# A perceiver kernel's opening: setup of the first attention stage spread over all engines

### Which function is being tuned?

```python
xn = _ln(x, ln1_s, ln1_b)                 # 128 x 32 x 128
cn = _ln(context, lnc_s, lnc_b)           # 128 x 257 x 128
q = xn @ Wq                               # 16 heads of 64
k, v = jnp.split(cn @ Wkv, 2, axis=-1)
k = concatenate((null_kv[0], k)); v = concatenate((null_kv[1], v))   # per head
sim = einsum('bhid,bhjd->bhij', q * 16 ** -0.5, k)
attn = softmax(where(mask, sim, -max), axis=-1)
out = einsum('bhij,bhjd->bhid', attn, v) @ Wo
return _ln(out, lno_s, lno_b)
```

### What does the change do?

The loads are issued in the order in which they are used, on five semaphores of their own, the constants after the weights; VectorE and GpSimd no longer wait for the constants at the start. VectorE centres the value weights first and then makes the bias sums. GpSimd scales and centres the key weights and clears the null rows. ScalarE makes the mask's bias and copies both sets of head products out of PSUM. TensorE does the two sets of head products first, in separate banks, then the small products, and the last keys' values at the end. VectorE waits for the staged values only before it first writes their banks.

```diff
+    wv_centred, wk_centred = a["G"][:, 0:8, :], a["G"][:, 8:16, :]
...
-    for name, dst in (("lnc_b", cb_row), ("lnc_s", cs_row)):
-        k.loads.append((k.stage_no, dst, k.dram["L0_xattn_" + name].partition_broadcast(P)))
-    k.loads.append((k.stage_no, last_rows, k.dram["ctx_last"]))
-    for name, dst in (("wkT", a["wkT"]), ("wvT", a["wvT"]), ("wo", a["wo"]), ("wqT", a["wqT"]), ("cols", a["cols"]),
-                      ("mask", mask)):
-        k.loads.append((k.stage_no, dst, k.dram["L0_xattn_" + name]))
-    for name, dst in (("lno_s", a["xs_row"]), ("lno_b", a["xb_row"])):
-        k.loads.append((k.stage_no, dst, k.dram["L0_xattn_" + name].partition_broadcast(P)))
+    wv_in, wk_in, wo_in, last_in, scale_in = (k.plain_sig(f"L0_xattn_{n}_in").sem for n in ("wv", "wk", "wo", "last", "scale"))
+
+    def whole(name):
+        return k.dram["L0_xattn_" + name]
+
+    def on_all_rows(name):
+        return k.dram["L0_xattn_" + name].partition_broadcast(P)
+
+    def first_loads(sp, const_in):
+        sp.dma_start(cs_row, on_all_rows("lnc_s")).then_inc(wv_in, 16)
+        sp.dma_start(a["wvT"], whole("wvT")).then_inc(wv_in, 16)
+        sp.dma_start(cb_row, on_all_rows("lnc_b")).then_inc(wk_in, 16)
+        sp.dma_start(a["wkT"], whole("wkT")).then_inc(wk_in, 16)
+        sp.dma_start(a["wo"], whole("wo")).then_inc(wo_in, 16)
+        sp.dma_start(a["wqT"], whole("wqT")).then_inc(wo_in, 16)
+        sp.dma_start(k.const[:, :], k.dram["const"]).then_inc(const_in, 16)
+        sp.dma_start(last_rows, k.dram["ctx_last"]).then_inc(last_in, 16)
+        sp.dma_start(a["cols"], whole("cols")).then_inc(last_in, 16)
+        sp.dma_start(mask[:, :], whole("mask")).then_inc(last_in, 16)
+        sp.dma_start(a["xs_row"], on_all_rows("lno_s")).then_inc(scale_in, 16)
+        sp.dma_start(a["xb_row"], on_all_rows("lno_b")).then_inc(scale_in, 16)
+
+    k.first_loads = first_loads
...
+    U_out, null_out, row_out, zl_out = k.bank[0][:, 0:16], k.bank[1][0:32, :], k.bank[2][:, 0:P], k.bank[3][:, 0:P]
+    values_out = k.psum[:, 3:7, :]
+
+    def product_of(first_bank, n):
+        return k.psum[:, first_bank + 2 * n:first_bank + 2 * n + 2, :].rearrange("p a (c m) -> p a c m", m=P)
+
+    def of_heads(t, n):
+        return t.rearrange("p (a c o) m -> p o a c m", o=2, a=2)[:, n]
...
+        pool.memset(a["mask_low"], -1e30)
+        pool.memset(zk_flat[:, 0:512], 0.0).then_inc(cleared.sem, 1)
+        pool.wait_ge(wv_in, 32)
+        pool.wait_ge(wk_in, 32)
+        pool.tensor_tensor(a["scaled"], a["wkT"], bc(cs_row, 1, 8), ALU.mult).then_inc(keys_scaled.sem, 1)
+        pool.wait_ge(keys_scaled.sem, keys_scaled.at(1))
+        pool.tensor_tensor(wk_centred, a["scaled"], bc(a["scaled"][:, :, P - 1], 2, P), ALU.subtract
+                           ).then_inc(keys_ready.sem, 1)
         pool.wait_ge(last_step.sem, last_step.at(2))
         pool.tensor_tensor(k.vareps[:, :], k.meanvar[:, 1:2], k.ln_eps6[:, :], ALU.add).then_inc(last_step.sem, 1)
         pool.wait_ge(last_step.sem, last_step.at(3))
         power(k.rstd[:, :], k.vareps[:, :]).then_inc(last_step.sem, 1)
+        pool.wait_ge(k.const_in, 16)
         plan.run(pool, one)
...
-        def per_head(left, right):
+        def per_head(first_bank, left, right):
...
+        pe.wait_ge(wo_in, 32)
         pe.wait_ge(setup_ready.sem, setup_ready.at(1))
-        per_head(a["wvT"], a["wo"]).then_inc(setup_written.sem, 1)
+        per_head(0, wv_centred, a["wo"]).then_inc(setup_written.sem, 1)
+        pe.wait_ge(keys_ready.sem, keys_ready.at(1))
+        per_head(4, a["wqT"], wk_centred).then_inc(setup_written.sem, 1)
+        pe.wait_ge(heads_kept.sem, heads_kept.at(1))
+        pe.wait_ge(setup_ready.sem, setup_ready.at(2))
         for c in range(8):
-            pe.matmul(T[0][:, 0:16], a["wqT"][:, c, :], rhsU[:, c, :], start=(c == 0), stop=(c == 7))
+            pe.matmul(U_out, a["wqT"][:, c, :], rhsU[:, c, :], start=(c == 0), stop=(c == 7))
         for j in range(4):
             for t in range(4):
-                pe.matmul(T[1][0:32, j * P:(j + 1) * P], nl[:, 2 * t + j // 2, j % 2, :], a["wo"][:, 2 * t + j // 2, :],
+                pe.matmul(null_out[:, j * P:(j + 1) * P], nl[:, 2 * t + j // 2, j % 2, :], a["wo"][:, 2 * t + j // 2, :],
                           start=(t == 0), stop=(t == 3), skip_group_check=True)
         for c in range(8):
-            mm = pe.matmul(PV[:, 0:P], vb_rep[:, c, :], a["wo"][:, c, :], start=(c == 0), stop=(c == 7))
+            mm = pe.matmul(row_out, vb_rep[:, c, :], a["wo"][:, c, :], start=(c == 0), stop=(c == 7))
         mm.then_inc(setup_written.sem, 1)
         pe.wait_ge(last_step.sem, last_step.at(6))
-        pe.transpose(M[:, 0:P], zl, ident).then_inc(last_step.sem, 1)
-        pe.wait_ge(setup_ready.sem, setup_ready.at(2))
-        per_head(a["wqT"], a["wkT"]).then_inc(setup_written.sem, 1)
+        pe.transpose(zl_out, zl, ident).then_inc(last_step.sem, 1)
         pe.wait_ge(setup_ready.sem, setup_ready.at(3))
+        pe.wait_ge(heads_kept.sem, heads_kept.at(2))
         for t in range(4):
-            mm = pe.matmul(S[:, t, :], a["zlT"][:, :], a["N"][:, 4 * t:4 * t + 4, :].rearrange("p h c -> p (h c)"), start=True,
-                           stop=True)
+            mm = pe.matmul(values_out[:, t, :], a["zlT"][:, :], a["N"][:, 4 * t:4 * t + 4, :].rearrange("p h c -> p (h c)"),
+                           start=True, stop=True)
         mm.then_inc(values_written.sem, 1)
         plan.run(pe, one)
...
+        act.wait_ge(last_in, 48)
+        act.wait_ge(cleared.sem, cleared.at(1))
+        act.activation(bias[:, :], mask[:, :], ACT.Identity, scale=1e30, bias=a["mask_low"]).then_inc(bias_ready.sem, 1)
+        act.wait_ge(setup_written.sem, setup_written.at(1))
+        for n in range(2):
+            ins = act.activation(of_heads(a["N"], n), product_of(0, n), ACT.Copy)
+        ins.then_inc(heads_kept.sem, 1)
+        act.wait_ge(setup_written.sem, setup_written.at(2))
+        for n in range(2):
+            ins = act.activation(of_heads(a["G"], n), product_of(4, n), ACT.Copy, scale=0.25)
+        ins.then_inc(heads_kept.sem, 1)
         act.wait_ge(values_written.sem, values_written.at(1))
-        act.activation(zn_all[:, 0:1024].rearrange("p (t c) -> p t c", t=2), S[:, 0:2, :], ACT.Copy)
-        act.activation(zn_all[:, 1024:2048].rearrange("p (t c) -> p t c", t=2), S[:, 2:4, :], ACT.Copy
+        act.activation(zn_all[:, 0:1024].rearrange("p (t c) -> p t c", t=2), values_out[:, 0:2, :], ACT.Copy)
+        act.activation(zn_all[:, 1024:2048].rearrange("p (t c) -> p t c", t=2), values_out[:, 2:4, :], ACT.Copy
                        ).then_inc(staged.sem, 1)
         plan.run(act, one)
...
+            if t.i is None and t.o == 0 and b == 0 and n == 0:
+                dve.wait_ge(staged.sem, staged.at(1))
             dve.tensor_copy(S[:, 2 * n:2 * n + 2, KEYS], a["ns"][:, u:u + 2]).then_inc(null_set.sem, 1)
...
+        dve.wait_ge(wv_in, 32)
+        first(dve.tensor_tensor(wv_centred, a["wvT"], bc(cs_row, 1, 8), ALU.mult))
+        first(dve.tensor_copy(a["last8"], wv_centred[:, :, P - 1]))
+        dve.tensor_tensor(wv_centred, wv_centred, bc(a["last8"], 2, P), ALU.subtract).then_inc(setup_ready.sem, 1)
+        dve.wait_ge(wk_in, 32)
+        for src, dst in (("wkT", "kb"), ("wvT", "vb")):
+            first(dve.tensor_tensor(setup, a[src], bc(cb_row, 1, 8), ALU.mult))
+            first(dve.tensor_reduce(a[dst], setup, X_AXIS, ALU.add))
+        dve.wait_ge(last_in, 48)
         dve.bn_stats(k.stat[:, :], last_rows).then_inc(last_step.sem, 1)
         dve.wait_ge(last_step.sem, last_step.at(1))
         dve.memset(k.carrier[:, :], 0.0)
         dve.bn_aggr(k.meanvar[:, :], k.stat[:, :]).then_inc(last_step.sem, 1)
-        for src, dst in (("wkT", "kb"), ("wvT", "vb")):
-            first(dve.tensor_tensor(setup, a[src], bc(cb_row, 1, 8), ALU.mult))
-            first(dve.tensor_reduce(a[dst], setup, X_AXIS, ALU.add))
-        for w in (a["wvT"], a["wkT"]):
-            first(dve.tensor_tensor(w, w, bc(cs_row, 1, 8), ALU.mult))
-            first(dve.tensor_copy(a["last8"], w[:, :, P - 1]))
-            first(dve.tensor_tensor(w, w, bc(a["last8"], 2, P), ALU.subtract))
+        dve.wait_ge(k.const_in, 16)
         dve.tensor_copy(vb_rep, bc(a["vb"], 2, P))
         first(dve.tensor_scalar(a["kb"], a["kb"], col["null_key"], -1.0, ALU.subtract, ALU.mult))
+        first(dve.tensor_scalar(a["nvb"], a["vb"], col["null_value"], -1.0, ALU.subtract, ALU.mult))
         dve.tensor_tensor(rhsU, bc(a["kb"], 2, 16), k.c("pair_head").rearrange("p (c h) -> p c h", c=8), ALU.mult)
-        first(dve.tensor_scalar(a["nvb"], a["vb"], col["null_value"], -1.0, ALU.subtract, ALU.mult))
-        first(dve.memset(zk_flat[:, 0:512], 0.0))
+        dve.wait_ge(cleared.sem, cleared.at(1))
         for t in range(4):
             ins = dve.tensor_tensor(nl[:, 2 * t:2 * t + 2, :, 16 + 4 * t:20 + 4 * t],
```

(50 more changed lines are left out.)

### What did one profiled run look like?

One profiled execution on the slowest core, in us unless ns is written; L12 is line 12 of the kernel. 1 busy time (PEld: TensorE's weight loads), 2 busy tenths in 40 slices (PEclk: granted clock), 3 DMA queues, 4 the chain that ended last, 5 costly groups with the idle time before them and its releaser, 6 DMA issues.

```text
span 5167.2 us, 141323 instructions
## 1 busy us (share of the span) xinstructions
PE 4622.0 (89%) x50169; PEld 3665.1 (71%) x50169; DVE 3170.0 (61%) x9513; ACT 2153.5 (42%) x5339; POOL 1854.0 (36%) x2796
## 2 busy tenths in 40 slices
PE   6999999989999999895929999777999998988999
PEld 4777777779957777674717777665577777876776
DVE  5777777756546666465426665774466657874443
ACT  2444444422224444341305555342255555543333
POOL 3555555511013333345053443880034434430000
PEclk9999999999989999996969999898899998988999
DMA  1000000040001000000221110002211100006665
GB/s 71 18 18 18 18 17 18 18 140 2 1 17 31 31 29 29 1 0 30 76 55 34 33 33 25 0 0 55 57 34 33 33 25 1 0 0 128 142 145 133
DMA packets 112438, 199.72 MB, mean 39 GB/s; under 512 B 13315, under 2 KB 54659, under 8 KB 111259
## 3 DMA queue, kind: packets, MB, share of 16 engines
q1 hardware_dynamic: 108147, 188.67, 14.1%
q0 software_dynamic: 4096, 8.40, 0.6%
HBM read 183.29 MB, written 18.97 MB: 39 GB/s over the span
## 4 chain that ended last, share of the span: by engine, by line
PE 75%; DVE 9%; issue 6%; ACT 4%; POOL 4%; DMA 1%; POOLq 1%; DVEq 0%; ACTq 0%; SPq 0%
PE psum_banks L561 6%; PE psum_banks L3099 6%; PE psum_banks L3108 5%; PE psum_banks L566 5%; PE psum_banks L626 4%; PE psum_banks L670 4%; PE psum_banks L677 3%; PE psum_banks L1646 3%; PE psum_banks L630 3%; PE psum_banks L1681 2%; PE psum_banks L2127 2%; PE psum_banks L2794 2%; PE psum_banks L1622 2%; ACT scratch L1764 1%; PE psum_banks L2114 1%
## 5 line engine op out<-in xcount | busy, mean ns | idle before, releaser
L793 DVE TENSOR_REDUCE scratch<-psum_banks 128x2 f32<-128x514 f32 x768 | 531.6, 692 | 402.0 <-PE psum_banks L561 397.9
L712 ACT ACTIVATE scratch<-psum_banks 128x512 f32<-128x512 f32 x768 | 458.7, 597 | 490.6 <-PE psum_banks L571 478.1
L566 PE MATMUL psum_banks<-scratch 32*128 32x128 f32 x6144 | 637.8, 309 | 8.1 <-ACT scratch L712 6.1
L561 PE MATMUL psum_banks<-scratch 32*128 32x257 f32 x3072 | 571.8, 437 | 50.8 <-DVE scratch L794 50.8
L566 PEld LDWEIGHTS psum_banks<-scratch 32*128 32x128 f32 x6144 | 475.2, 185 | 17.3 <-ACT scratch L712 8.6
L3108 PEld LDWEIGHTS psum_banks<-w_L_ffn_down,scratch 128*128 128x128 f32 (+1 forms) x2560 | 335.8, 193 | 156.3 <-issue 127.3
L561 PEld LDWEIGHTS psum_banks<-scratch 32*128 32x128 f32 x3072 | 253.7, 187 | 270.9 <-issue 172.2
L3099 PE MATMUL psum_banks<-scratch,w_L_ffn_up 128*128 128x512 f32 (+1 forms) x752 | 383.7, 605 | 7.5 <-DVE scratch L3286 7.5
L3286 DVE TENSOR_TENSOR scratch<-scratch 128x512 f32<-128x512 f32 x304 | 210.3, 692 | 267.6 <-ACT scratch L3152 233.3
L3152 ACT ACTIVATE scratch<-psum_banks 128x512 f32<-128x512 f32 x320 | 190.8, 597 | 432.2 <-PE psum_banks L3099 430.9
L3108 PE MATMUL psum_banks<-w_L_ffn_down,scratch 128*128 128x128 f32 (+1 forms) x2560 | 343.0, 278 | 9.6 <-DVE scratch L3286 9.6
(11 more groups left out here) (496 smaller groups left out, 12238.8 us busy)
## 6 DMA issues: line engine op xcount, KB each, us to landing
scratch<-route_T SPq DMA_DIRECT2D x136, 512.0 KB, 7.2
scratch<-in_ctx SPq DMA_DIRECT2D x99, 514.0 KB, 3.6
scratch<-in_ctx_rows SPq DMA_DIRECT2D x130, 128.0 KB, 2.1
scratch<-route_T SPq DMA_DIRECT2D x8, 1024.0 KB, 9.0
expert_rows<-in_ctx SPq DMA_DIRECT2D x10, 512.0 KB, 16.3
scratch<-expert_rows SPq DMA_DIRECT2D x16, 192.0 KB, 2.7
expert_out<-scratch SPq DMA_DIRECT2D x16, 192.0 KB, 2.1
w_L_ffn_up<-in_L_ffn_up SPq DMA_DIRECT2D x1, 2992.0 KB
```

Of the source, the lines that this page charges most:

```text
L561: return pe.matmul(S[:, g % 2, :], qbd[q, t.odd, (s // 2) * P:(s // 2 + 1) * P], kT_of[q, t.odd, s // 2, :], start=True, stop=True)
L566: return pe.matmul(W[:, g % 2, c * P:(c + 1) * P], kT_of[q, t.odd, b, c * P:(c + 1) * P], qbd[q, t.odd, b * P:(b + 1) * P], start=True, st ...
L712: act.activation(pT[:, b % 2, 2 * h:2 * h + 2].rearrange("p t c q -> p t (c q)"), W, ACT.Exp).then_inc(exp_ready.sem, 1)
L793: dve.tensor_reduce(parts[:, r.t.odd, 2 * h:2 * h + 2, 0, b], S, X_AXIS, ALU.max, negate=True)
```

### How long did it take before?

| What | Value |
|---|---|
| time, median of 3 runs | 5175.02 us (5172.45 to 5175.79) |
| profiled execution, its own time | 5168.97 us |
| its span in the profile | 5167.2 us |
| mean granted TensorE clock | 0.947 |
| busy share of TensorE, VectorE, ScalarE, GpSimd | 89%, 61%, 42%, 36% |
| share of the chain that ended last: TensorE, VectorE | 75%, 9% |

### What was predicted before the run?

One chain of waits bounds the first 51 us; the first tile starts at about 31 instead of 51.05 us, 20 us saved, less 1 us for last keys' values not hidden: 5156 us, range 5150 to 5163.

### Faster or slower?

New time over old: 0.996, so close to no change.

The kernel took 5155.75 us (median; 5153.28 to 5159.2) beside 5175.64 us (5172.45 to 5176.85) for the kernel before: a ratio of 0.996, 95% interval 0.995 to 0.997, so 19.9 us less. The profiled execution was the one of 5155.75 us, with a span of 5154.0 us and a mean granted clock of 0.946; busy shares of TensorE, VectorE, ScalarE and GpSimd are 90%, 61%, 42% and 36%, and the chain that ended last is 75% TensorE and 9% VectorE, as before. These averages don't show the change, so the opening is read row by row.

A forecast was written before the change was run, and what follows sets the result against it.

The forecast's parts named there:

- the norm at 31 us: End of the opening: VectorE takes the first tile at about 31 us instead of 51.05 us, 20 us saved.
- That the opening bounds the first 51 us, and time off it comes off the total: First 51 us: no engine is full, one chain of waits through loads, VectorE, TensorE and VectorE again sets the time.
- VectorE starts at about 11 us: Front of the opening: with signalled load groups VectorE needs only the value weights, starting at about 11 instead of 14.73 us.
- TensorE starts near 14 us and VectorE's sums end near 21 us: After VectorE's three passes (2.7 us) TensorE starts, before at 28.18 us; bias sums and null rows run beside its products.
- GpSimd ends its passes at 17 to 20 us and the key products end near 22 us: GpSimd's two 1024-element passes, each about twice 2.1 us by one reading, begin near 12 us; key products take 2.06 to 3.77 us.
- The three small product groups take 7.5 us: TensorE after the key products: 7.5 us as before, ending near 29.5 us; four VectorE copies (1.4 us) follow.
- The last keys' values run beside the first tile's norm: After the small products: 3.70 us on TensorE and 2 us of copies mostly hidden, 1 us taken off for the rest.
- Head products and their copies off VectorE's path: Opening: first head products (3.77 us) end near 18 us; the head copies are ScalarE's, off the chain.
- GpSimd and VectorE holding each other up, for some 6 us: Way to fail in the opening: with slow first products and a values-store stall, about 5170 us, within the noise.
- slow first products: Way to fail: TensorE's first products stay at the slow rate all opening; with the other two ways, about 5170 us.

### Why was the prediction right in its total and wrong in its sum?

The forecast was 5156 us, and 5155.75 us was measured, 19.9 us below the kernel before. The main cause is a shorter opening: in two traces of each kernel the first tile's first weighted sums begin 13.9 to 16.7 us earlier, and the second stage's first norm, where the first stage is over, 13.0 to 16.7 us. Behind that both kernels take the same time, 4098.2 and 4101.1 us before, 4098.0 and 4101.4 us after.

Along the chain of waits in the first trace of each kernel, the first tile's norm comes 14.55 us earlier: VectorE's start gives 3.8 us, the first head products off the chain 3.8 us, the key products and the copies behind the small products 3.4 us, and the last keys' values 7.1 us; the small products take back 3.3 us and VectorE's own work ahead of them 0.2 us.

The forecast put all 20 us into the opening, with the norm at 31 us; it came at 36.50 us, and at 34.90 us in a second trace. That the total still came out is luck: the opening gave 4 to 5.5 us less than forecast, and the timed medians 3 to 6 us more than the traced openings, for which the forecast had no term.

- *That the opening bounds the first 51 us, and time off it comes off the total:* right. The 13.85 us that the first trace pair shows at the first weighted sums were 13.0 us at the second stage's first norm (1069.01 to 1056.05 us) and 13.2 us in the spans.
- *VectorE starts at about 11 us:* right, 10.93 us. That this takes as much off the opening is not borne out by itself: with only the loads and the start changed, VectorE and TensorE began 4.1 us earlier, but the small products stretched from 7.5 to 11.5 us, the norm began at 50.88 us, and the second stage no earlier than before. Yet that kernel's timed median was 7.3 us lower (5169.89 beside 5177.19 us; ratio 0.9989, 0.998 to 0.9999). From it to the changed kernel the medians fall by 13.4 to 14.1 us, and the second stage's first norm comes 14.0 to 16.6 us earlier. So what the traced openings lack of the 19.9 us seems to come with the loads and the start; no trace shows where it lies.
- *TensorE starts near 14 us and VectorE's sums end near 21 us:* too early, at 15.79 and 24.4 us. The forecast asked what GpSimd loses to VectorE, and left out of its sum what VectorE loses to GpSimd. VectorE's 8-column copy took 2.19 us and ended at 14.38 us, 0.03 us behind GpSimd's first pass (11.61 to 14.35 us); its first bias product took 2.92 us over GpSimd's second (14.43 to 17.39 us). Without overlap they take 0.17 and 1.22 us, so 3.7 us are lost, against 2.6 us of key passes that VectorE was spared. With the key weights centred on VectorE both were short again, and the small products' operands were ready at 23.40 instead of 24.59 us. In these rows it goes by which began first: VectorE's products that began at 10.93 and 14.41 us, ahead of a GpSimd pass, kept their 1.23 us, and the two operations that began inside a pass ended behind it. The Trainium skill says in "GPSIMD Engine Reference", section "1. Specifications", that GpSimd shares its SBUF interfaces with VectorE and contends with VectorE instructions with two SBUF inputs or in a 2-port mode; by that, the trace agrees, with 2.92 us for a two-input product. Whether the copy, with its one input, ran in such a mode no trace here shows.
- *GpSimd ends its passes at 17 to 20 us and the key products end near 22 us:* right, 17.39 and 21.06 us.
- *The three small product groups take 7.5 us:* the term that failed most: 10.8 us, and 9.2 us in the second trace. The forecast moved the measured 7.5 us to a place where TensorE had just idled 3.5 us (3.1 us in the second trace). The granted clock averaged 0.68 between 24.6 and 35.3 us, and sat at 0.50 from 26 to 32 us; in the second trace it averaged 0.84. Worked out from these, the lower clock took about 3.4 and 1.7 us from the two, which is the whole of the stretch. With 24 extra products in that gap, and 8 ahead of the first head products, it was 1.0 there, and the groups took 7.5 us. The Trainium skill's "TensorE: Matmul & The Clock Gate", section "What's actually happening", says that a clock gate halves the array's 2.4 GHz unless recent activity releases it; by that, the trace agrees, with 0.50 behind the idle 3.5 us.
- *The last keys' values run beside the first tile's norm:* right, and the largest single piece. Before, the norm waited 7.1 us (43.98 to 51.05 us) for these products and ScalarE's table load and copies. With VectorE waiting for them again the changed kernel took 5161.46 us, 5 to 6 us more, and the norm began at 42.20 us, 5.7 us later; the table load of 1.28 us comes early in the changed kernel, at 14.53 us, and is not part of that wait.
- *Head products and their copies off VectorE's path:* right; in the first traces this is the 3.8 and 3.4 us of the chain above. No run prices it alone: from the kernel with the new start alone to the one that waits for the values the norm moves from 50.88 to 42.20 us, 8.7 us, which holds every other move as well.

So the small products' operands came 2.6 us later than forecast (24.59 instead of 22 us) and the products took 1.7 to 3.3 us longer, which puts the norm 4 to 5.5 us behind the 31 us. The forecast named GpSimd and VectorE holding each other up, for some 6 us, and slow first products among its ways to fail, and gave VectorE's loss and slower small products no share in its likeliest sum. What made up for them in the total stays open. The traced executions of the kernel before took 5168.97 and 5173.11 us, below its medians of 5175.64 and 5177.19 us, and single executions of it ranged from 5159 to 5182 us. Its two traces differ by 4.1 us in span, 1.2 us in the first stage and 2.9 us behind it. Which stage holds the microseconds of the slower executions was not settled.

### What carries over to other kernels?

When a serial setup is spread over engines, price each moved operation in both directions: what the helper loses, and what the engine that was relieved loses beside it. Take a TensorE duration to a new place only together with the idle time ahead of it, and read the granted clock there. Work that nothing needs until much later, here the values of the last keys, is cheap to move: 5 to 6 us came from the place of one wait.

### What did the hardware show beyond expectation?

A copy of eight columns on VectorE took 2.19 us when it began inside a 1024-column GpSimd pass, and 0.17 us without one; a 1024-column product that began 0.02 us ahead of such a pass kept its 1.23 us. TensorE started 4.1 us earlier ran at its slower rate for longer: with only the loads and the start changed the 32 matmul instructions of the null rows took 5.97 us instead of 3.68 us, though TensorE had been busy from 24.07 us without a gap. The profile's granted clock reads 1.00 there, but its first record of the clock comes at 36.0 us, so durations told more than the clock column. And the opening of one and the same kernel moved by 1.6 us between two executions (norm at 36.50 and 34.90 us), with the operands ready at 24.59 us in both and the granted clock at 0.68 and 0.84 behind that.
